# Projecting and turning the next chunk's heads one step sooner in an attention

**Profile.** How to read it: one execution, slowest core, us unless ns; L and a number is a source line. 1 busy time by engine, 2 the same in 40 slices (tenths; PEclk the granted TensorE clock), 3 DMA queues, 4 the chain that set the end, 5 groups by cost and what they waited for, 6 DMA issues and landing times.

```text
span 1810.5 us, 38442 instructions
## 1 busy us (share of the span) xinstructions
PE 1583.8 (87%) x13744; PEld 1173.8 (65%) x13744; DVE 1153.4 (64%) x1811; ACT 904.9 (50%) x2232; POOL 1231.3 (68%) x1010
## 2 busy tenths in 40 slices
PE   6699999987999999999999966878888867599998
PEld 5456656665878787878788853324344425499997
DVE  7778898875444444444445545889999998633332
ACT  5678888842433333333344437544444435455553
POOL 4647777631566666666687734999999996456664
PEclk9899999985999999999999988999999998599999
DMA  6004444337444343434365452001111235388885
GB/s 211 24 30 128 146 131 133 105 115 253 107 96 112 94 112 94 114 92 115 94 170 146 109 153 78 1 27 30 28 41 41 88 115 186 127 255 263 256 260 148
DMA packets 148865, 218.53 MB, mean 121 GB/s; under 512 B 49144, under 2 KB 109200, under 8 KB 143568
## 3 DMA queue, kind: packets, MB, share of 16 engines
q1 hardware_dynamic: 115296, 132.26, 23.0%
q0 software_dynamic: 33392, 83.82, 18.6%
HBM read 144.02 MB, written 72.00 MB: 119 GB/s over the span
## 4 chain that ended last, share of the span: by engine, by line
PE 40%; POOL 29%; issue 14%; DVE 9%; ACT 2%; DMA 2%; POOLq 0%; DVEq 0%; ACTq 0%; SPq 0%
PE ps L789 37%; POOL BIG L2397 15%; POOL XD L2547 5%; DVE BIG L1368 4%; POOL BIG L2558 3%; POOL BIG L2557 3%; POOL BIG L2535 3%; DMA BIG<-HB,BIG 2%; DVE BIG L1920 2%; PE ps L906 1%; ACT BIG L1966 1%; PE ps L1155 1%; ACT BIG L2269 0%; PE ps L966 0%; PE ps L1228 0%
## 5 line engine op out<-in xcount | busy, mean ns | idle before, releaser
L789 PE MATMUL ps<-BIG 128*128 128x256 f16 (+9 forms) x11304 | 1291.1, 287 | 133.3 <-DVE BIG L1898 33.7
L789 PEld LDWEIGHTS ps<-BIG 128*128 128x128 f16 (+3 forms) x11304 | 971.3, 101 | 412.3 <-issue 113.8
L2397 POOL TENSOR_TENSOR BIG<-BIG 128x256 f16<-128x256 f32 (+6 forms) x548 | 740.1, 1386 | 332.9 <-ACT BIG L1966 321.6
L1966 ACT ACTIVATE BIG<-BIG 128x512 f16<-128x512 f32 (+3 forms) x543 | 326.3, 660 | 241.3 <-DVE BIG L1368 185.7
L1368 DVE TENSOR_TENSOR BIG<-BIG 128x512 f16<-128x512 f32 (+10 forms) x342 | 282.1, 834 | 216.6 <-ACT BIG L1966 181.7
L1966 ACT ACTIVATE BIG<-ps 128x64 f32<-128x64 f32 (+6 forms) x687 | 238.7, 420 | 175.7 <-PE ps L1086 88.7
L1368 DVE TENSOR_TENSOR BIG<-ps,BIG 128x512 f32<-128x512 f32 (+2 forms) x389 | 276.4, 773 | 13.3 <-PE ps L789 12.0
L1368 DVE TENSOR_TENSOR BIG<-BIG,ps 128x512 f32<-128x512 f32 (+2 forms) x149 | 98.9, 664 | 248.0 <-PE ps L789 168.5
L1920 DVE TENSOR_REDUCE BIG<-BIG 128x160 f32<-128x2560 f32 x64 | 183.1, 2861 | 0.0
L2535 POOL DMA_INDIRECT BIG<-HB,BIG x109 | 109.2, 1002 | 70.5 <-DVE BIG L1368 39.2
L2547 POOL DMA_INDIRECT XD<-BIG x70 | 120.5, 1722 | 28.6 <-issue 14.9
(11 more groups left out here) (149 smaller groups left out, 956.1 us busy)
## 6 DMA issues: line engine op xcount, KB each, us to landing
WD<-BIG SPq DMA_DIRECT2D x80, 256.0 KB
BIG<-in_v SPq DMA_DIRECT2D x32, 512.0 KB
BIG<-in_w SPq DMA_DIRECT2D x24, 512.0 KB
BIG<-WD SPq DMA_DIRECT2D x32, 384.0 KB, 7.7
HB<-BIG SPq DMA_DIRECT2D x64, 128.0 KB, 2.5
WG<-BIG SPq DMA_DIRECT2D x32, 256.0 KB
BIG<-WD SPq DMA_DIRECT2D x16, 512.0 KB, 5.1
XD<-X SPq DMA_DIRECT2D x32, 128.0 KB, 2.5
```

The costliest lines, as they stand in the source:

```text
L789: return e.matmul(o, lhsT, rhs, start=start, stop=stop, skip_group_check=True)
L1966: return e.activation(o, i, ACT.Copy)
L2397: return e.tensor_tensor(o, a, b, op)
```

**Starting point.**

| | before |
|---|---|
| median of 3 runs | 1813.47 us (1812.81 to 1813.96) |
| profiled execution, its own time | 1812.34 us |
| span of its trace | 1810.5 us |
| busy PE, DVE, ACT, POOL | 1583.8, 1153.4, 904.9, 1231.3 us |
| second attention's loop, POOL saturated | about 1168 to 1500 us of the span |

**Computes.**

```python
qkvw = x @ w_qkvw                       # x: 8 x 512 x 256
# ... split in chunks and parts, q, k, v, w
q, k, v = (shp(q), shp(k), shp(v))      # reshape to (B*G, H, -1, HD), swap axes: HD = 4, H = 16
scores = q @ k.swapaxes(-2, -1) * scale
attn = jax.nn.softmax(scores, axis=-1)
o = (attn @ v).swapaxes(1, 2).reshape(B, S, dim)
return o * w.reshape(B, S, dim) @ w_out
```

**Modification.** The heads of chunks 2 to 7 are projected from step `8c - 11` on, where it was `8c - 10`, and the queries and keys of every next chunk are turned in steps 3 and 4 of a chunk, where it was 4 and 5. The steps in which chunk 1's heads are projected (0 to 3, four each) stay, so that its first two turns now stand in the same step as its last four heads. All engines take the place of this work from the same two functions; no instruction is added or removed.

```diff
         def heads_by_step(c):
             if c == 1:
                 return {0: 4, 1: 4, 2: 4, 3: 4}
-            return {8 * c - 10 + n: k for n, k in enumerate((3, 3, 3, 3, 2, 2))}
-
-        heads_at = {q: [] for q in range(-10, 8 * 8)}
+            return {8 * c - 11 + n: k for n, k in enumerate((3, 3, 3, 3, 2, 2))}
+
+        heads_at = {q: [] for q in range(-11, 8 * 8)}
...
         def turns_next(q):
 
-            return {4: (0, 1), 5: (2, 3)}.get(q % 8, ()) if q < 56 else ()
+            return {3: (0, 1), 4: (2, 3)}.get(q % 8, ()) if q < 56 else ()
```

**Outcome.** New time over old: 0.9953, so close to no change.

The kernel got faster: 1807.68 us median (1804.37 to 1811.62, 10 runs) against 1813.84 us (1811.44 to 1820.07, 10 runs) of the kernel before. The ratio on record is 0.9953, with a 95% interval of 0.9940 to 0.9967, which is 6 to 11 us of 1813.5. The ratio of the two medians themselves is 0.9966, or 6.2 us, at the weak end of that interval. The profiled execution took 1807.9 us, and its trace spans 1806.1 us.

A forecast was written before the change was run, and what follows sets the result against it. GpSimd was taken to set the second attention's pace: 8.8 us of waits at six later boundaries, less about 1 us for VectorE, little from the first boundary, giving 1805.5 us, with 1802.5 to 1810 in 8 cases of 10.

The forecast's parts named there:

- The main cause: Second attention, six later chunk boundaries: GpSimd's waits for the copies of turned queries and keys, 8.8 us, lie on the path.
- the time of the turns is what counts: Second attention: copies from steps 4 and 5 come too late; one step sooner, about 5.9 us, they should be in time.
- the turns hide in TensorE's own idle time: Step 3 of a chunk: two turns hold TensorE 2.43 us, which fits into the 2.72 us it idles anyway.
- the first boundary: Chunk 0, step 3: gains little, as turns and copies, about 3 us, delay the exponentials and eat the 3.18 us wait.
- The deduction for VectorE: Second attention: VectorE, busy 44.75 to 45.09 us a chunk, becomes nearly as tight as GpSimd; about 1 us taken off.
- what follows the loop simply starts sooner: After the second attention's loop: what follows starts sooner by as much as the loop gains.

**Why the forecast held, and where it was off.**

**The main cause.** GpSimd set the pace of the second attention, busy 45.8 to 46.2 us in each chunk of some 47.4 us, and the only thing it waited for was the copy of the turned queries and keys: 12.0 us in seven waits, one ahead of each new chunk. With the turns a step sooner, these waits are gone: in the trace after, GpSimd runs 187 products in one stretch of 327.81 us, and the five chunks from step 15 to 55 (by the starts of VectorE's maxima, one a step) take 229.84 us in place of 237.33. These 7.49 us are the five waits between those chunks, 7.64 us (1.57 + 1.74 + 1.61 + 1.49 + 1.23). The whole kernel took 0.9953 of the time before (0.9940 to 0.9967).

**That the time of the turns is what counts, held.** With the heads packed to end a step sooner but the turns in the old steps, there was no gain (ratio 1.0012, 0.9994 to 1.0029) and 11.1 us of the waits stayed. With the turns and heads a step later than before, the waits grew to 5.4 to 8.5 us and the kernel took 1849.82 us.

**That the turns hide in TensorE's own idle time, held.** TensorE waited 2.72 us for GpSimd ahead of the scores of step 3 in chunk 2; after the change two turns stand there (2.28 us), and TensorE still waits 1.11 us. From 1170 to 1490 us its waits for GpSimd fell from 24.8 to 5.6 us, while those for VectorE's maxima rose from 26.9 to 38.7 us.

**The first chunk was sized a little low.** The forecast gave nothing for the first boundary: the turns would cost 3 us behind the heads of step 3 and eat the wait of 3.18 us. They did cost 2.85 us (that step took 8.53 us, and 5.68 us with the first chunk's turns left in the old steps), and GpSimd's waits up to the new chunk's first product hardly fell, from 4.08 us (0.47 + 0.43 + 3.18) to 3.69. Steps 4 to 15 were still 1.74 us shorter than before. These waits make 0.4 us of that, and no run shows where the rest comes from: with the same first turns and the heads packed into five steps the stretch took 63.62 us against 63.92 before, but one of its steps took 6.64 us at a granted clock of 0.74, where the change's took 5.07.

**The deduction for VectorE was wrong here.** The forecast took off 1 us since VectorE, busy 44.8 to 45.1 us a chunk, would become nearly as tight as GpSimd. In the change next to nothing of the five chunks' waits was lost to it: 7.49 of 7.64 us came through, and from 1265 to 1450 us GpSimd was busy for all 185.00 us. But the margin is as thin as it was thought. VectorE was busy for 180.06 of these 185.00 us, and with the turns sooner and the heads packed four into one step, GpSimd's waits for the copies were gone too, and yet the five chunks took 233.97 us, as the chain then ran through VectorE, TensorE and ScalarE, where four heads made a step 5.88 us long in place of 5.04 and two steps at a granted clock of 0.74 took 6.66 us each in place of 5.22.

**The total.** 8 us were forecast off 1813.5, which is a ratio of 0.9956; the ratio on record is 0.9953, and the medians are 6.2 us apart (0.9966). The forecast 1805.5 us lies 2.2 us below the median of 1807.68 us. That the total came so near is in part luck: from step 4 to 63 the loop of the profiled pair was 9.72 us shorter, more than forecast, and 4.83 us were lost before step 4, where the forecast had nothing and which the moved work does not explain. Of the last chunk's wait of 1.17 us the stretch behind it (step 55 to 63) shows 0.49 us in the profiled pair; there a step took 6.10 us at a granted clock of 0.56 after the change and 5.04 us at 1.00 before, 1.06 us against it. That what follows the loop simply starts sooner, held: from the last maximum to the end it was 310.4 us before and 310.9 after.

**What to carry to other kernels.**

On an engine that is busy for 97% of a repeating stretch, look for the few waits that it still has at the stretch's borders: here 1.2 to 1.7 us every 47.4 us, of which 7.49 of 7.64 us in five chunks could be had without taking away an instruction. Ask what the moved work lands on: a slot in which its own engine waits for the same bottleneck costs nothing (TensorE's turns), and one that is already full lengthens its step (four heads, 5.88 us in place of 5.04). Once the bottleneck never waits, what is left is to give it less work; no run here tried that.

The trace shows what such work costs on either engine. Products of 128 partitions by 1024 elements took 2.06 us on GpSimd and 1.21 us on VectorE, which reads one operand from PSUM (groups of instructions with shapes, before, 1265 to 1450 us; busy us, mean ns):

```profile
L2397 POOL TENSOR_TENSOR BIG<-BIG 128x1024 f32<-128x1024 f32 x72 | 145.9, 2057 | 6.1 <-ACT BIG L1966 6.1
...
L1368 DVE TENSOR_TENSOR BIG<-ps,BIG 128x1024 f32<-128x1024 f32 x32 | 38.9, 1214 | 0.0
```

The Trainium skill, "Trainium Architecture — The Big Picture", section "The five engines, in one table", says that GpSimd is not for streaming elementwise work, at which it is 2 times slower than VectorE; the trace agrees in kind, with 1.7 times. Here VectorE has little room to take more, 44.8 of 47.4 us being busy.

**What the runs showed of the hardware that was not expected.**

TensorE came out of the stretch ahead of the loop at its lower level, and when it rose differed from one trace to the next. From 1128 to 1138.8 us the granted clock was 0.71 in the trace before and 0.50 (1.2 of 2.4 GHz) in that after; TensorE had been busy 9.01 of the 13 us ahead of that (1115 to 1128) before and 11.01 after, both at 0.50. The same 34 matmuls between the loop's second and third maximum then took 4.86 us at 1.00 and 6.59 us at 0.71 (stretch, length, busy PE, PEld, DVE, ACT, POOL, granted clock; before, then after):

```profile
1134.96:1140.63 5.67, 4.86 (x34) 2.64 (x34) 2.42 (x3) 4.07 (x16) 5.67 (x4) 1.00 0.00 0
```

```profile
1138.07:1145.47 7.40, 6.59 (x34) 3.35 (x34) 2.42 (x3) 3.65 (x16) 6.07 (x4) 0.71 0.00 0
```

A single step inside the loop can fall back too: the step after the last boundary ran at 0.56 after the change, where it had run at 1.00 before (before, then after).

```profile
1453.24:1458.28 5.04, 2.99 (x17) 0.94 (x16) 5.04 (x5) 1.48 (x4) 5.04 (x4) 1.00 0.09 26
```

```profile
1448.84:1454.94 6.10, 4.41 (x12) 0.94 (x13) 5.13 (x5) 2.02 (x5) 6.10 (x5) 0.56 0.05 15
```

The first of these does not follow the moved work: with the heads alone packed to end sooner, and with chunk 1's turns left in the old steps, that step took 7.4 us too, but with the turns alone sooner and with all one step later 5.7 us, as before. The loop's first maximum came between 1130.6 and 1138.0 us in the six traces, with the same work ahead of it. Each kernel was traced once, and that of before reached its first maximum earliest, so how much of this varies between executions of one kernel is not shown. A pair of single traces therefore can't be subtracted end to end for an effect of this size; the stretch in which the change acts has to be cut out first.
